# Where a mixture-of-experts stage gets its slot list, its tile plan and its shared tiles: moved ahead of it, onto the chip

### What is the reference?

```python
scores = sigmoid(x @ gate_w.T) + bias                  # 1024 tokens, 16 experts
topk_w, topk_idx = top_k(scores, 4)
topk_w = topk_w / (sum(topk_w) + 1e-20)
z = silu(x @ Wg[e].T) * (x @ Wu[e].T)                  # for each expert e, inner width 256
out = sum over e of cw[:, e] * (z @ Wd[e].T)
out = out + silu(x @ Sg.T) * (x @ Su.T) @ Sd.T         # the shared expert, all tokens
x = x + layernorm(out)
```

### Which lines change?

The plan, the two remaining shared tiles, the first routed tile's weights and its row gather are put at the end of the core phase. The slot list, 16,640 triples, is read into SBUF with one DMA; slot numbers are laid out so that consecutive 128 slots lie across the partitions. The three fetches of a routed tile become three GpSimd copies from that list at an address loaded into a register. In the last normalisation the small GpSimd operations run over four token blocks at a time instead of one, and VectorE's eight additions come after all eight statistics. Some buffers are moved to make room.

```diff
 core phase, SyncE, at its end
-            sp.wait_ge(s_eout, 16 * EARLY)
+            sp.wait_ge(s_plan, 1)
...
+            e = sp.value_load(tiles[0:1, 0:1], min_val=0, max_val=E1 - 1)
+            sp.dma_start(moe["raw_gu"][:], io["gu"][bass.ds(e, 1)].rearrange("a p k n -> p (a k) n")).then_inc(moe["s_rg"], 16)
+            sp.dma_start(moe["raw_dn"][:], io["dn"][bass.ds(e, 1)].rearrange("a p k n -> p (a k) n")).then_inc(moe["s_rd"], 16)
+            sp.wait_ge(moe["s_scattered"], 16 * TOP1 * NB)
+            lists = moe["lists"]
+            sp.dma_start(lists[:].rearrange("p n a -> p (n a)"), io["slots"].rearrange("(p n) a -> p (n a)", p=P)
+                         ).then_inc(moe["s_lists"], 16)
+            for q in range(2, N_SHARED):
+                e_store(q)
+            sp.wait_ge(s_eout, 16 * N_SHARED)
 core phase, GpSimd, at its end
+            pool.wait_ge(s_plan, 1)
+            pool.wait_ge(moe["s_lists"], 16)
...
+            nc.gpsimd.tensor_copy(moe["ids"][:], moe["lists"][:, bass.ds(at, 2), 0:1]).then_inc(moe["s_ids"], 1)
...
+                nc.gpsimd.indirect_dma_start(moe["xg"][:, c, :], None, io["rows"],
 core phase, TensorE, at its end (VectorE: plan_tiles, then e_gate and e_z_low of 2 and 3)
+            nc.tensor.matmul(plan_at[:, 0:MAX_TILES], moe["counts"][:, NB, :], ones[:, 0:MAX_TILES], start=True,
...
+            e_rise(2)
...
+            e_rise(3)
+            e_fall(2)
+            e_fall(3)
 expert phase, the loop
-            for v in range(LEFT):
-                body(v, v % 2, 0, [v >= d for d in range(5)])
             last = rounds(eng)
...
 expert phase, SyncE
-                sp.dma_start(ids[par][:], slots_of(sp, v)).then_inc(s_ids[par], 16)
...
-                    sp.dma_start(share[par][:], slots_of(sp, v - 2)).then_inc(s_share[par], 16)
...
-                    sp.dma_start(ids_out[n][:], slots_of(sp, w)).then_inc(s_ids_out[n], 16)
 expert phase, GpSimd
+                if exist[2]:
+                    if not early(v, 4):
+                        pool.wait_ge(s_yc, 2 * v - 6)
+                        apart(pool)
+                    pick(share[par], 2, v - 2).then_inc(s_share[par], 1)
...
+                    pick(ids_out[n], 1, w).then_inc(s_ids_out[n], 1)
...
+            def pick(dst, column, tile):
+                at = pool.value_load(table[0:1, bass.ds(tile + MAX_TILES, 1)], min_val=0, max_val=ROW_STEP - 2)
+                src = lists[:, bass.ds(at, 2), column:column + 1]
+                return nc.gpsimd.tensor_copy(dst[:], src.bitcast(F32) if column == 2 else src)
...
+                pick(ids[par], 0, v).then_inc(s_ids[par], 1)
 last normalisation, GpSimd
-            for i in range(NB):
-                pool.wait_ge(s_mv, i + 1)
...
+            for n in range(2):
+                half = slice(n * NB // 2, (n + 1) * NB // 2)
+                pool.wait_ge(s_mv, (n + 1) * NB // 2)
+                nc.gpsimd.tensor_scalar(ve[:, half, :], mv[:, half, 1:2], EPS, 1.0, ALU.add, ALU.mult).then_inc(s_ve, 1)
...
```

More of the change, by code:

```diff
@@ L582, in core_phase @@
             turned = [f.sb(f"turned{n}", [P, 2, QUART]) for n in range(2)]
+            t_cos1 = f.sb("t_cos1", [P, 2, QUART])
+            t_sin = f.sb("t_sin", [P, 2, QUART])
+            pieces = [[f.sb(f"piece{part}{n}", [P, 2, QUART], BF16) for part in range(PARTS)] for n in range(2)]
         e = Buffers(nc, ctx, "e_", semaphores)
-        e_y = [e.sb(f"y{q}", [P, 2, H]) for q in range(EARLY)]
+        e_y = [e.sb(f"y{q}", [P, 2, H]) for q in range(N_SHARED)]
         e_sil, e_z = ([e.sb(f"{name}{n}", [P, 2, WIDE]) for n in range(2)] for name in ("sil", "z"))
         e_z_hi, e_z_lo = ([e.sb(f"{name}{n}", [P, 2, WIDE], F32R) for n in range(2)] for name in ("z_hi", "z_lo"))
-        e.sb("gap", [P, REP, 512])
-        x_hi, x_lo = (e.sb(name, [P, KC, WIDE], F32R) for name in ("x_hi", "x_lo"))
+        x_hi, x_lo = [], []
+        for n in range(2):
+            x_hi.append(e.sb(f"x_hi{n}", [P, KC, WIDE], F32R))
+            x_lo.append(e.sb(f"x_lo{n}", [P, KC, WIDE], F32R))
+        cnt = e.sb("cnt", [E1, MAX_TILES])
+        n_t = [e.sb(f"n_t{j}", [E1, MAX_TILES]) for j in range(S // WIDE)]
+        flags = e.sb("flags", [E1, 3, MAX_TILES])
+        plan_row = e.sb("plan_row", [1, 3, MAX_TILES])
+        since, tile_at, in_use = (e.sb(n, [1, MAX_TILES]) for n in ("since", "tile_at", "in_use"))
+        rounds_f = e.sb("rounds_f", [1, 1])
+        e.sb("rest", [P, 7 * MAX_TILES // 4])
         mraw = [b.sb(f"mraw{c}", [P, MAXIMA[c], 1 if c == 0 else 2]) for c in range(2)]
@@ L649, in core_phase @@
         n_hi, n_lo = r.sb("n_hi", [P, KC, QUART], F32R), r.sb("n_lo", [P, KC, QUART], F32R)
-        t_cos = [r.sb(f"t_cos{n}", [P, 2, QUART]) for n in range(2)]
-        t_sin = r.sb("t_sin", [P, 2, QUART])
-        pieces = [[r.sb(f"piece{part}{n}", [P, 2, QUART], BF16) for part in range(PARTS)] for n in range(2)]
+        t_cos = [r.sb("t_cos0", [P, 2, QUART]), t_cos1]
         (s_nTp, s_n_hi, s_n_lo, s_qk, s_vp, s_table, s_rope, s_turned, s_high, s_rest, s_mid, s_low, s_v) = map(
@@ L671, in core_phase @@
         place, chosen = r.sb("place", [P, E1]), r.sb("chosen", [P, E1])
+        whole = r.sb("whole", [P, 4, TOP1])
+        s_whole = sem("s_whole")
         s20, g20 = r.sb("s20", [P, E1 + 4]), r.sb("g20", [P, E1 + 4])
@@ L679, in core_phase @@
                   "s_gsum", "s_gden", "s_grec", "s_cw"))
+        uval, tri16 = r.sb("uval", [E1, MAX_TILES]), r.sb("tri16", [E1, E1])
+        tiles, plan_at = moe["tiles"], psA[0:E1, 0:4 * MAX_TILES]
+        s_cnt, s_cntd, s_n, s_cum, s_flags, s_prow, s_rowd, s_calc, s_plan = map(
+            sem, ("s_cnt", "s_cntd", "s_n", "s_cum", "s_flags", "s_prow", "s_rowd", "s_calc", "s_plan"))
         s_rows = [sem(f"s_rows{n}") for n in range(2)]
@@ L934, in _ @@
                 SECTIONS[LAST].step(slot, parts[1], oldest_first=False)
+            pool.wait_ge(s_plan, 1)
+            pool.wait_ge(moe["s_lists"], 16)
+            apart(pool)
+            at = pool.value_load(tiles[0:1, MAX_TILES:MAX_TILES + 1], min_val=0, max_val=ROW_STEP - 2)
+            nc.gpsimd.tensor_copy(moe["ids"][:], moe["lists"][:, bass.ds(at, 2), 0:1]).then_inc(moe["s_ids"], 1)
+            pool.wait_ge(moe["s_ids"], 1)
+            for c in range(2):
+                nc.gpsimd.indirect_dma_start(moe["xg"][:, c, :], None, io["rows"],
+                                             bass.IndirectOffsetOnAxis(ap=moe["ids"][:, c, :], axis=0)
+                                             ).then_inc(moe["s_xg"], 16)
         @block.scalar
@@ L1081, in e_high @@
                     act.wait_ge(s_rest, 3 * N_SHARED)
+                    for n in range(2):
+                        act.wait_ge(s_keep[n], 16 * BLOCKS * 3 * N_SHARED // 2)
+                if i == 6:
+                    act.wait_ge(s_eup, 1)
                 act.wait_ge(s_mTc, i + 1)
@@ L1127, in _ @@
                 SECTIONS[LAST].step(slot, parts[1])
+            for q in (2, 3):
+                e_silu(q)
+                e_z_high(q)
+            for q in (2, 3):
+                e_out(q)
         @block.vector
@@ L1322, in m_slot @@
                 dve.wait_ge(s_slot8, i + 1)
-                nc.vector.tensor_scalar(moe["slot"][:, TOP1 * i:TOP1 * (i + 1)], slot8[:, i, 0:TOP1], -1.0, None,
-                                        ALU.add).then_inc(s_slot, 1)
+                slots_of = slot8[:, i, 0:TOP1]
+                nc.vector.tensor_scalar(whole[:, 0, :], slots_of, 1.0 / P, -(P + 1) / (2.0 * P), ALU.mult, ALU.add).then_inc(s_whole, 1)
+                dve.wait_ge(s_whole, 4 * i + 1)
+                nc.vector.tensor_scalar(whole[:, 1, :], whole[:, 0, :], ROUND, None, ALU.add).then_inc(s_whole, 1)
+                dve.wait_ge(s_whole, 4 * i + 2)
+                nc.vector.tensor_scalar(whole[:, 2, :], whole[:, 1, :], -ROUND, None, ALU.add).then_inc(s_whole, 1)
+                nc.vector.tensor_scalar(whole[:, 3, :], slots_of, -1.0, float(ROW_STEP), ALU.add, ALU.mult).then_inc(s_whole, 1)
+                dve.wait_ge(s_whole, 4 * i + 4)
+                nc.vector.scalar_tensor_tensor(out=moe["slot"][:, TOP1 * i:TOP1 * (i + 1)], in0=whole[:, 2, :],
+                                               scalar=1.0 - SLOT_ROWS, in1=whole[:, 3, :], op0=ALU.mult,
+                                               op1=ALU.add).then_inc(s_slot, 1)
                 dve.wait_ge(s_cw, i + 1)
@@ L1330, in m_slot, with plan_tiles @@
                         accum_out=rows_of[:, TOP1 * i + k, 2:3].bitcast(F32)).then_inc(s_wk, 1)
+            def plan_tiles():
+                dve.wait_ge(s_cnt, 1)
+                nc.vector.tensor_copy(cnt[:], plan_at[:, 0:MAX_TILES]).then_inc(s_cntd, 1)
+                dve.wait_ge(s_cntd, 1)
+                nc.vector.tensor_scalar(n_t[0][:], cnt[:], 0.0, None, ALU.is_gt).then_inc(s_n, 1)
+                for j in range(1, S // WIDE):
+                    dve.wait_ge(s_n, j)
```

(153 more changed lines are left out.)

161 lines of the change are left out of this document (51 added, 110 removed).

### What does the profiler show before the change?

How to read it: one execution, slowest core, us unless ns; L and a number is a source line. 1 busy time by engine, 2 the same in 40 slices (tenths; PEclk the granted TensorE clock), 3 DMA queues, 4 the chain that set the end, 5 groups by cost and what they waited for, 6 DMA issues and landing times. The chain is left out here.

```text
span 1279.5 us, 24199 instructions
## 1 busy us (share of the span) xinstructions
PE 1043.5 (82%) x8374; PEld 728.5 (57%) x8374; DVE 798.3 (62%) x1722; ACT 661.9 (52%) x1288; POOL 441.0 (34%) x730
## 2 busy tenths in 40 slices
PE   0877998889988998799998899887389888897870
PEld 0874554446645456454555445455288778787760
DVE  2667786767776677577778877614355455555433
ACT  2332774654565475455555556653256555555542
POOL 3322442422322123233323442222214454544444
PEclk9997998979999899898999889997598998999895
DMA  5254322111313111411242231011458888988855
GB/s 191 70 174 129 99 93 90 63 34 34 96 34 105 48 31 59 126 56 47 60 125 67 59 72 35 18 40 50 180 183 218 215 234 217 234 211 234 215 100 148
DMA packets 107378, 143.80 MB, mean 112 GB/s; under 512 B 24095, under 2 KB 71071, under 8 KB 103808
## 3 DMA queue, kind: packets, MB, share of 16 engines
q1 hardware_dynamic: 94608, 115.21, 28.9%
q0 software_dynamic: 12672, 27.32, 11.0%
HBM read 98.00 MB, written 44.29 MB: 111 GB/s over the span
## 5 line engine op out<-in xcount | busy, mean ns | idle before, releaser
L1137 DVE TENSOR_REDUCE b_mraw<-b_psU 128x1 f32<-128x512 f32 (+2 forms) x728 | 375.1, 550 | 144.2 <-PE b_psU L1395 96.6
L946 ACT ACTIVATE c_pt<-b_psE 128x512 f32<-128x512 f32 (+2 forms) x604 | 319.0, 557 | 278.8 <-PE b_psE L1420 276.4
L1392 PE MATMUL b_psU<-b_stack 96*128 96x512 bf16 (+2 forms) x728 | 243.1, 346 | 27.5 <-DMA b_stack<-k_stack_scratch 14.9
L1420 PE MATMUL b_psE<-b_stack 99*128 99x256 bf16 (+1 forms) x1208 | 220.9, 273 | 14.5 <-ACT c_pt L946 11.8
L1440 PE MATMUL b_psO<-c_pt,v 128*32 128x256 f32 (+3 forms) x2304 | 167.5, 405 | 6.0 <-ACT b_ob L961 3.0
L1420 PEld LDWEIGHTS b_psE<-b_stack 99*128 99x128 bf16 x1208 | 93.0, 102 | 102.9 <-ACT c_pt L946 58.2
L1392 PEld LDWEIGHTS b_psU<-b_stack 96*128 96x128 bf16 x728 | 71.6, 100 | 120.7 <-DVE b_mraw L1137 60.6
L2028 PE MATMUL m_psG<-m_x_hi,m_gu_hi 128*128 128x256 f32 x448 | 134.0, 299 | 0.6 <-DVE m_z L1974 0.6
L2028 PE MATMUL m_psG<-m_x_lo,m_gu_hi 128*128 128x256 f32 x448 | 130.7, 292 | 0.0
L2028 PE MATMUL m_psG<-m_x_hi,m_gu_lo 128*128 128x256 f32 x448 | 130.2, 291 | 0.0
L851 POOL TENSOR_SCALAR_AFFINE_SELECT c_pt<-c_pt 128x1024 f32<-128x1024 f32 (+1 forms) x80 | 73.6, 919 | 125.7 <-ACT c_pt L946 125.6
(11 more groups left out here) (292 smaller groups left out, 1988.8 us busy)
## 6 DMA issues: line engine op xcount, KB each, us to landing
m_raw_gu<-in_gu SPq DMA_DIRECT2D x27, 1024.0 KB, 6.7
m_raw_dn<-in_dn SPq DMA_DIRECT2D x27, 512.0 KB, 4.7
b_stack<-q_stack_scratch SPq DMA_DIRECT2D x64, 192.0 KB, 2.8
q_stack_scratch<-a_piece SPq DMA_DIRECT2D x48, 128.0 KB, 2.0
q_stack_scratch<-c_piece SPq DMA_DIRECT2D x48, 128.0 KB, 2.0
ctx_scratch<-b_ob SPq DMA_DIRECT2D x16, 256.0 KB, 2.5
c_ctx_raw<-ctx_scratch SPq DMA_DIRECT2D x64, 64.0 KB
ctx_scratch<-b_ob SPq DMA_DIRECT2D x32, 128.0 KB, 1.8
```

What stands on the lines that cost most here:

```text
L946: nc.scalar.activation(pt[at % P_BUFS][:, j, 0:width], psE[E_BANK[E_AT["score", k]]][:, 0:width], ACT.Exp, scale=SCALES[X // (KINDS * NKV) ...
L1137: nc.vector.tensor_reduce(raw, psU[U_BANK[u]][:, 0:nk], AX.X, ALU.max).then_inc(s_max, 1)
L1392: last = nc.tensor.matmul(out[:, 0:nk], stack[0:STACK, slot, q0:q0 + P], stack[0:STACK, slot, k_at:k_at + nk], start=True, stop=not diagonal)
L1420: last = nc.tensor.matmul(psE[E_BANK[E_AT["score", k]]][:, col:col + to - q0], stack[rows, slot, k_at:k_at + P], stack[rows, slot, q_at:q_ ...
```

### How fast was the old version?

| | before |
|---|---|
| median of 3 runs | 1279.64 us (1279.38 to 1282.59) |
| the profiled execution's own time | 1281.27 us |
| its span in the profile | 1279.5 us |
| granted TensorE clock, mean | 0.913 of full |
| TensorE matmul busy | 1043.5 us, 82% |
| VectorE / ScalarE / GpSimd busy | 798.3 / 661.9 / 441.0 us |
| routed gathers and scatters | 52 and 52 (two for each of 26 tiles) |

### Faster or slower?

Change in run time: -2.3%.

| | before | after |
|---|---|---|
| median | 1281.05 us (4 runs) | 1251.13 us (1250.29 to 1252.71, 4 runs) |
| ratio | | 0.9768, 95% interval 0.9749 to 0.9787 |
| span of the profiled execution | 1279.5 us | 1249.6 us |
| granted TensorE clock, mean | 0.913 | 0.922 |

What follows compares the result with a forecast made beforehand. It took the shared tiles ahead of the first routed up-product and each routed tile's wait on a ring to set the time. Gains of 10 (start), 20 (loop), 3 and 2 us (end) make 35 off 1279.6: 1245 us, range 1224 to 1268.

Steps and rivals of the forecast that it cites:

- The ring loses its slot fetch and SyncE's queue: In the loop of routed tiles: without slot fetch and SyncE's queue, gathers can be issued a tile earlier.
- Half of the 40.4 us that TensorE waits for gathers comes back, 20 us: In the routed tiles' loop: half of TensorE's 40.4 us of waits for gathers is regained, 20 us.
- GpSimd pays about 1 us for each of three copies: GpSimd, per routed tile: three register loads and copies at 1 us each, on top of about 7.
- GpSimd becomes the ring itself: Loop, slower case: scatter wait and three copies between gathers, 0.8 us more per tile, about 1286 us; chance of slower 0.08.
- The core phase ends 8 to 10 us later and the first routed up-product comes at 930 instead of 940: Start of expert phase: shared tiles moved earlier lengthen the core phase by 8 to 10 us, yet 10 us gained.
- the hole from 880 to 910 us: Before the expert phase: TensorE busy for 8 of 30 us; the shared tiles go there but don't fit whole.
- The end gains 5 us: Kernel's end: target-id fetch leaves the scatter chain, about 3 us; last normalisation, 22 us, loses perhaps 2.
- the forecast of 35 us off: Whole kernel: the gains at start, loop and end sum to 35 us off 1279.6, giving 1245 us.

### Why was the prediction right, and where its sum was off?

**The main cause.** The kernel became 29.9 us faster because the gather of a routed tile no longer waits for token ids that SyncE fetched from DRAM behind two other fetches. The loop, from the first to the last routed tile's turned rows, took 288.4 us before and 258.2 after; with the three fetches put back into the changed kernel, and nothing else, it took 288.9 us and the kernel was as slow as before (1281.0 us, ratio 1.0012, 0.9981 to 1.0042).

**"The ring loses its slot fetch and SyncE's queue": right.** The ring is what each routed tile waited on in turn: SyncE issues the fetch of its ids behind other work, the fetch lands, GpSimd gathers the rows, they land, TensorE turns them. Both parts count, and the queue counts more. In the trace before, one turn of the ring had 4.5 us of SyncE's queue and 3.1 us of fetch. With only the gather's ids fetched again the loop was 9.1 us longer, with only the other two fetches (the scatter's ids and the weights of the sum) 3.1 us, with all three 30.7 us. With all three issued but used by nobody the kernel took 1239.3 us: it was the waiting, not the traffic. The Trainium skill, "DMA: Bandwidth & Descriptors", section "Latency and other measured facts", says that a DMA's fixed cost comes mostly from HBM access and grows with the load on it. The trace before agrees as to the load: a fetch of ids, 256 triples or 3 KB, took 1.6 to 5.5 us to land, median 3.7, and from 980 to 1190 us, with the DMA engines busy for 0.87 to 0.89, never less than 3.0; that HBM access is the reason no run here shows. The Trainium skill, on the same page, section "Rules for kernel authors", advises to coalesce many small transfers into one. The kernel whose fetches nobody used shows that here they cost only where somebody stood behind them.

**"Half of the 40.4 us that TensorE waits for gathers comes back, 20 us": too small; 30.2 us came back.** The step took the waits on one line for all that the ring costs. Those waits fell by 13.8 us only (40.4 to 26.6). But in the windows from 980 to 1190 us the matmuls themselves also ran faster: before, 1187 recorded matmuls in 210 us with 176.0 us busy, or 148 ns each, at a granted clock of 0.92 to 0.93; after, 1343 with 189.5 us busy, or 141 ns each, at 0.95 to 1.00. Per matmul that is 7 ns of busy and 13 ns of idle time less: about a third of the loop's gain is the clock, which of its two levels (1.2 and 2.4 GHz) stood at the lower for less of the time once the waits at the gathers had become fewer (15 before, 11 after). With the three fetches put back it was 0.93 again in the same windows. The share is worked out from the rows and wasn't tried alone.

**"GpSimd pays about 1 us for each of three copies": near.** In the changed trace the copy for the gather takes 1.1 us from the end of a scatter's issue to the gather (1106.28 to 1107.37), the other two 1.4 us together (1101.38 to 1102.78), 2.5 us a tile. That GpSimd becomes the ring itself, the way to a slower kernel, came half true: it now waits 45.6 us for scatters that have not landed, and from 1020 to 1100 us the chain of waits lies on scatters for 68.9%. But a tile in the new loop takes 10.3 us on average (258.2 us over 25 steps) and 11.5 before, so the kernel still gains.

**"The core phase ends 8 to 10 us later and the first routed up-product comes at 930 instead of 940": failed.** The core phase ended about 24 us later: its successor's first instructions came at 932.6 instead of 908.2. Of that 7.8 us came with the attention in front (below), and from the last gate block's slots on it took 28.2 us instead of 11.6. The first routed up-product came at 943.76. The late shared tiles don't run in the hole from 880 to 910 us but behind the last gate block, as TensorE takes them in program order (903.2 to 924.3 us); the plan stands behind the first of them, the slot list's DMA behind the plan (issued 916.5, usable 923.6), and then comes the change of phase and one more gather, which lands at 941.7. Seen from the last gate block's slots the start still gained 4.3 us, not 10. With the two tiles' products left out it gained only about 3.5 us more, so their length was not the main hold.

**"The end gains 5 us": 3.2 us, as two terms of opposite sign.** The normalisation gave 4.0 us and not 2: GpSimd's chain of small operations runs twice in place of eight times, and from the first statistics to the end it took 16.8 instead of 20.8 us (16.7 to 17.5 in all seven traces of the changed kernel and its edits). The drain of the scatters, from the last routed tile's turned rows to the first statistics, took 0.8 us more and not 3 less. The fetches of target ids left it, but they were not what held it: with all three fetches put back it took the same 38.8 us. Why it didn't become shorter stays open.

**What the sum didn't have: the attention in front.** The last gate block came 7.8 us later in the first pair of traces. Part of it is spread: in seven traces of the changed kernel and its edits this mark lay between 895.7 and 904.4 us. Part seems to be the change's, which puts eight more split operations (four on ScalarE, four on VectorE) and 32 small VectorE operations there. From the first gate block's slots to the last one's it was 199.1 us in the one trace of the kernel before and 202.6 to 205.7 in all seven, while the mark of the first gate block lay on both sides of the old 697.5 (692.3 to 699.9). The kernel with the fetches put back also keeps the gains at the start and the end, about 6 us, and still is no faster than before. No run isolates that; it stays open. That the forecast of 35 us off came close was thus luck in part, through errors that cancelled: about 6 us too much at the start, 2 too much at the end and 8 of attention left out, against 10 too little in the loop.

### What carries over to other kernels?

Where a small lookup stands ahead of a gather, follow the ring to its end and count what stands ahead of it in the issuing engine's program order, not only its own latency: here two fetches that cost 3 us alone and one that cost 9 cost 31 together. The wait that a profile puts on one line need not be all that the ring behind it costs: here that wait fell by 13.8 us and the loop by 30.2, as other gaps and the clock came back with it. Before counting a hole for moved work, say behind which instruction of the same engine that work will stand: here the two shared tiles could start only behind the last gate block, and from its slots to the next phase it took 28.2 us instead of 11.6, about 17 more and not 8 to 10.

### What was not expected of the hardware?

- Three more DMAs a tile, 11,091 packets in all, made the loop no slower: 251.8 us with them unused against 258.2 and 258.9 without. The scatters landed no sooner (7.4 us in the median with and without), so why the loop was even a little shorter stays open.
- The same attention program ended its last gate block anywhere from 895.7 to 904.4 us, 0.7% of the kernel, while the loop of the changed kernel repeated within 1 us (258.2 and 258.9). Differences of a few us between kernels have to be read from a mark inside the trace, not from the total.
